# Mixing the third layer's weights in two steps of 32x128 row groups instead of four steps of 32x32 tiles

**Profiler page.** The page is one execution under the profiler, slowest core; times in us unless marked ns, Lnnn a source line. Parts: engine busy times, 40 slices in busy tenths (PEclk is TensorE's granted clock), DMA queues, the critical chain, the costliest instruction groups (busy, mean ns, idle before and its releaser), DMA issues.

```text
span 112.5 us, 3126 instructions
## 1 busy us (share of the span) xinstructions
PE 107.0 (95%) x905; PEld 73.6 (65%) x905; DVE 75.1 (67%) x230; ACT 49.9 (44%) x97; POOL 17.7 (16%) x90
## 2 busy tenths in 40 slices
PE   5999999999999999999999999899999999999980
PEld 4434444343896687677989999799999423455450
DVE  1465689999756968955645676767675457868651
ACT  4230422225483544464474767646642532633540
POOL 4000000004340220220222222222200131311000
PEclk9999999999999999999999999999999999999999
DMA  3899999991899997555998499999999999999211
GB/s 86 297 360 422 415 422 422 420 416 79 262 417 420 246 244 241 149 163 143 207 257 311 140 292 363 398 235 180 289 397 401 396 403 402 402 395 360 65 47 47
DMA packets 15024, 32.64 MB, mean 290 GB/s; under 512 B 1920, under 2 KB 7072, under 8 KB 15008
## 3 DMA queue, kind: packets, MB, share of 16 engines
q1 hardware_dynamic: 15008, 32.46, 86.4%
HBM read 29.83 MB, written 2.62 MB: 288 GB/s over the span
## 4 chain that ended last, share of the span: by engine, by line
PE 93%; ACT 2%; DVE 1%; issue 1%
PE pg L902 16%; PE py L917 15%; PE pu L908 14%; PE pg L1025 7%; PE py L881 6%; PE pg L871 6%; PE pu L874 5%; PE pm L943 4%; PE py L1049 3%; PE pu L838 3%; PE pu L1038 2%; PE pg L842 2%; PE py L849 2%; PE pm L1011 2%; PE pm L954 2%; PE py L845 2%
## 5 line engine op out<-in xcount | busy, mean ns | idle before, releaser
L439 ACT COPY wt<-expert_sb 128x512 f32 x36 | 21.7, 618 | 12.0 <-PE pu L908 7.2
L396 POOL COPY xg<-x 128x32 f32 x72 | 12.3, 215 | 66.3 <-PE pu L908 40.9
L902 PEld LDWEIGHTS pg<-xg,wt 128*128 128x128 f32 x144 | 17.6, 192 | 5.5 <-issue 5.5
L902 PE MATMUL pg<-xg,wt 128*128 128x128 f32 x144 | 19.7, 280 | 0.5 <-issue 0.5
L708 DVE TENSOR_TENSOR hb<-pu,gl 128x512 f32<-128x512 f32 x18 | 12.4, 692 | 10.4 <-PE pu L908 6.5
L917 PE MATMUL py<-hb,wt 128*128 128x128 f32 x144 | 19.2, 276 | 0.0
L908 PE MATMUL pu<-xg,wt 128*128 128x128 f32 x144 | 19.0, 275 | 0.0
L725 DVE SCALAR_TENSOR_TENSOR x<-py,wslot,x 128x32 f32 x72 | 13.1, 245 | 7.2 <-PE py L917 6.0
L917 PEld LDWEIGHTS py<-hb,wt 128*128 128x128 f32 x144 | 17.5, 192 | 0.2
L908 PEld LDWEIGHTS pu<-xg,wt 128*128 128x128 f32 x144 | 17.5, 192 | 0.0
L452 ACT ACTIVATE gl<-pg 128x512 f32<-128x512 f32 x18 | 10.7, 597 | 10.6 <-PE pg L902 10.4
(11 more groups left out here) (154 smaller groups left out, 114.3 us busy)
## 6 DMA issues: line engine op xcount, KB each, us to landing
expert_sb<-expert_dram SPq DMA_DIRECT2D x8, 768.0 KB, 12.8
arena<-l3w_dram SPq DMA_DIRECT2D x16, 384.0 KB, 7.7
expert_sb<-l3w_dram SPq DMA_DIRECT2D x12, 384.0 KB, 11.8
arena<-expert_dram SPq DMA_DIRECT2D x4, 768.0 KB, 7.5
b<-l3b_dram SPq DMA_DIRECT2D x32, 80.0 KB, 3.2
mix_dram<-arena SPq DMA_DIRECT2D x16, 128.0 KB, 4.1
wmix<-mix_dram SPq DMA_DIRECT2D x4, 512.0 KB, 8.5
more_w<-l3w_dram SPq DMA_DIRECT2D x3, 384.0 KB, 9.7
```

The costliest lines, as they stand in the source:

```text
L396: nc.gpsimd.tensor_copy(xg[u][:, j * S:(j + 1) * S], x1[:, ds(offs[u * GB + j], S)]).then_inc(xg_ready[u], 1)
L439: return nc.scalar.copy(wt[u][:, lo:lo + I1], exw[:, ds(e, 1), lo:lo + I1].rearrange("p o n -> p (o n)"))
L902: last = mm(pg[u][:, c * TT:(c + 1) * TT], wt[u][:, c * P:(c + 1) * P], xg[u][:], start=True, stop=True)
```

**Old kernel.**

| | before |
|---|---|
| time, median of three runs | 115.69 us (114.03 to 115.7) |
| time of the profiled execution | 114.33 us |
| its span on the chip | 112.5 us |
| PE busy | 107.0 us (95% of the span) |
| DVE busy | 75.1 us (67%) |
| ACT busy | 49.9 us (44%) |
| DMA: bytes in all, mean rate | 32.64 MB, 290 GB/s |

**Reference program.**

```python
def layer0(x, w):  # LoRA, mixed by w
    return einsum('btc,oc->bto', x, W_base) + b_base + 2 * einsum('bter,eor,be->bto', h, Bs, w)
def layer1(x, w):  # 2 of 8 experts for each batch, and a shared one
    return sum(dense_w[:, e] * mlp(x, gate[e], up[e], down[e]) for e in range(8)) + mlp(x, shared)
def layer2(x, y):  # the mixing
    masked_w = weight * mask[None, :, :]
    w_bot = einsum('bg,got->bot', y, masked_w)
    return einsum('bnt,bot->bno', x, w_bot) + bias
def layer3(x, onehot):  # one expert for each batch
    e = argmax(onehot, axis=-1)
    return einsum('bsh,bdh->bsd', silu(up(x, e)) * gate(x, e), W_down[e]) + b_down[e]
x = x + layer0(x, c); x = x + layer1(x, c); x = x + layer2(x, c); x = x + layer3(x, c)
```

**Change tried.** The four steps after tiles 0 to 3 become two, numbered by the tiles 3 and 6. A step takes all four row groups (32 rows each) with the full 128 columns of conditions, one half of the columns of `lm`, and writes four banks: the two of `py` and the two of `pm`, in place of the two of `pm`. The down products of the tiles around a step are moved behind it and wait for the copies out of `py`. SyncE writes the planes of one row group at a time, after all biases but the last quarter, and all four reads of `wmix` stand behind the first eight loads of the fourth layer's weights, where two stood before. The loose tile starts one pair later (`LOOSE` 3 in place of 2) and its parts lie at other places. The hunk of ScalarE, which reorders its GELUs and copies to fit, is cut.

```diff
@@ -37,9 +37,9 @@
 TS = S // GB
 QW = TS * D
 LATE = 2 * C1 - 1
-MIX_AT = (0, 1, 2, 3)
-LOOSE = 2
-LOOSE_ADD = 4
+MIX_AT = (3, 6)
+LOOSE = 3
+LOOSE_ADD = 6
 
 
 WARM = 3
@@ -327,18 +327,17 @@
                     sp.dma_start(w3(b, 0, W3), l3w_d[ds(e[b % (B // 4)], 1)].rearrange("o p n -> p (o n)")
                                  ).then_inc(in_w3[b // GB], 16)
 
-            def write_planes(pair_of_r):
-
-                sp.wait_ge(plane_ready, 4 * (pair_of_r + 1))
-                for r in range(2 * pair_of_r, 2 * pair_of_r + 2):
-                    for j in range(GB):
-                        t = r * S + j * TS
-                        sp.dma_start(mix_d[:, t:t + TS, :].rearrange("b t o -> b (t o)"),
-                                     planes[j * B:(j + 1) * B, r * QW:(r + 1) * QW]).then_inc(mix_out, 16)
-
-            def read_planes(pair_of_r):
-                sp.wait_ge(mix_out, 16 * 2 * GB * (pair_of_r + 1))
-                for r in range(2 * pair_of_r, 2 * pair_of_r + 2):
+            def write_planes(r):
+
+                sp.wait_ge(plane_ready, GB + r + 1)
+                for j in range(GB):
+                    t = r * S + j * TS
+                    sp.dma_start(mix_d[:, t:t + TS, :].rearrange("b t o -> b (t o)"),
+                                 planes[j * B:(j + 1) * B, r * QW:(r + 1) * QW]).then_inc(mix_out, 16)
+
+            def read_planes():
+                sp.wait_ge(mix_out, 16 * GB * GB)
+                for r in range(GB):
                     rows = slice(r * S, (r + 1) * S)
                     sp.dma_start(wmix[rows, :, :], mix_d[:, rows, :].rearrange("b t o -> t b o")).then_inc(in_mix, 16)
 
@@ -350,17 +349,15 @@
             for n, e in enumerate(load(sp, loose, tab_e[0:1, N1:N1 + GB], EXPERT)):
                 sp.dma_start(wl[:, n, :], expert_d[ds(e, 1)].rearrange("o p n -> p (o n)")).then_inc(in_loose, 16)
             sp.wait_ge(tab3_ready, 1)
-            for part in range(2):
+            for part in range(3):
                 load_biases(part, experts3(part))
-            write_planes(0)
-            load_biases(2, experts3(2))
-            read_planes(0)
-            write_planes(1)
+            for r in range(GB):
+                write_planes(r)
             load_biases(3, experts3(3))
             e = experts3(0)
             sp.wait_ge(yl_done, 1)
             load_weights(range(B // 4), e)
-            read_planes(1)
+            read_planes()
             sp.wait_ge(mix_done, 2 * GB)
             load_weights(range(B // 4, B // 2), experts3(1))
             e = experts3(2)
...
@@ -682,15 +685,16 @@
                                            wslot[:, S1 + j:S1 + j + 1], x2[:, ds(offs[j], S)],
                                            ALU.mult, ALU.add).then_inc(loose_added, 1)
 
-            def keep_planes(n):
-
-                dve.wait_ge(in_wide, 16)
-                dve.wait_ge(mix_done, 2 * n + 2)
-                for rr in range(2):
-                    r, half = n // 2 * 2 + rr, n % 2
-                    V.scalar_tensor_tensor(planes[:, r * QW + half * 512:r * QW + (half + 1) * 512], diag,
-                                           diag_at[:, 2 * r + half:2 * r + half + 1], pm[rr][:],
-                                           ALU.is_equal, ALU.add).then_inc(plane_ready, 1)
+            def keep_plane(k, r):
+
+                n = MIX_AT.index(k)
+                bank_ = (py[(k - 1) % 2], py[k % 2], pm[0], pm[1])[r]
+                if r == 0:
+                    dve.wait_ge(in_wide, 16)
+                dve.wait_ge(mix_done, GB * n + r + 1)
+                V.scalar_tensor_tensor(planes[:, r * QW + n * 512:r * QW + (n + 1) * 512], diag,
+                                       diag_at[:, 2 * r + n:2 * r + n + 1], bank_[:],
+                                       ALU.is_equal, ALU.add).then_inc(plane_ready, 1)
 
             regs = registers(dve, "row", 2 * ROW1)
             even_odd = (regs[0:ROW1], regs[ROW1:])
@@ -748,21 +752,36 @@
                     dve.wait_ge(wslot_ready, 1)
                 if i < LAST1:
                     dve.load(even_odd[1 - i % 2], row(i + 1))
-                add_blocks(0, i, r[0:GB])
-                if i < LAST1:
+                if 2 * i + 1 in MIX_AT:
+                    keep_plane(2 * i + 1, 0)
+                    keep_plane(2 * i + 1, 1)
                     copy_gate(1, i + 1, r[2 * GB])
-                    if 2 * i in MIX_AT:
-                        keep_planes(MIX_AT.index(2 * i))
-                    if i == LOOSE:
-                        dve.wait_ge(gll_ready, 1)
-                        dve.wait_ge(ul_done, 1)
-                        V.tensor_tensor(hl, pm[1][:], gll, ALU.mult).then_inc(hl_ready, 1)
+                    keep_plane(2 * i + 1, 2)
+                    add_blocks(0, i, r[0:GB])
                     mult(0, i + 1)
-                add_blocks(1, i, r[GB:2 * GB])
-                if i < LAST1 - 1:
+                else:
+                    add_blocks(0, i, r[0:GB])
+                    if i < LAST1:
+                        copy_gate(1, i + 1, r[2 * GB])
+                        if 2 * i in MIX_AT:
+                            keep_plane(2 * i, 3)
+                        mult(0, i + 1)
+                if 2 * i + 2 in MIX_AT:
+                    keep_plane(2 * i + 2, 0)
+                    keep_plane(2 * i + 2, 1)
                     copy_gate(0, i + 2, r[2 * GB + 1])
+                    keep_plane(2 * i + 2, 2)
+                    add_blocks(1, i, r[GB:2 * GB])
+                else:
+                    add_blocks(1, i, r[GB:2 * GB])
+                    if i < LAST1 - 1:
+                        copy_gate(0, i + 2, r[2 * GB + 1])
                 if 2 * i + 1 in MIX_AT:
-                    keep_planes(MIX_AT.index(2 * i + 1))
+                    keep_plane(2 * i + 1, 3)
+                if i == LOOSE:
+                    dve.wait_ge(gll_ready, 1)
+                    dve.wait_ge(ul_done, 1)
+                    V.tensor_tensor(hl, pm[1][:], gll, ALU.mult).then_inc(hl_ready, 1)
                 if i == LOOSE + 2:
                     dve.load(loose, tab_off[0:1, S1:SA])
                 if i == LOOSE_ADD:
@@ -927,29 +946,28 @@
                 pe.wait_ge(wrow_ready, 1)
                 mm(pm[1][:, 0:SA], ones[:], wrow[:], start=True, stop=True).then_inc(wslot_done, 1)
 
-            def mix(n):
-
+            def mix(k):
+
+                n = MIX_AT.index(k)
                 if n == 0:
                     pe.wait_ge(in_wide, 16)
                     pe.wait_ge(masked, 2)
                     pe.wait_ge(tabs_ready, TABLES)
                     pe.wait_ge(wslot_ready, 1)
                 else:
-                    pe.wait_ge(plane_ready, 2 * n)
-                for j in range(GB):
-                    for rr in range(2):
-                        r, half = n // 2 * 2 + rr, n % 2
-                        rows = slice(r * S, (r + 1) * S)
-                        last = mm(pm[rr][j * B:(j + 1) * B, :], cond_mix[rows, j * B:(j + 1) * B],
-                                  lm[rows, half * 512:(half + 1) * 512], start=True, stop=True)
-                        if j == GB - 1:
-                            last.then_inc(mix_done, 1)
+                    pe.wait_ge(plane_ready, GB * n)
+                for tile in (k - 3, k - 2):
+                    pe.wait_ge(y_added[tile % 2], (tile // 2 + 1) * GB)
+                for r, bank_ in enumerate((py[(k - 1) % 2], py[k % 2], pm[0], pm[1])):
+                    rows = slice(r * S, (r + 1) * S)
+                    mm(bank_[:], cond_mix[rows, :], lm[rows, n * 512:(n + 1) * 512], start=True, stop=True
+                       ).then_inc(mix_done, 1)
 
             def loose_gate_up():
                 pe.wait_ge(in_loose, 16 * GB)
                 pe.wait_ge(xl_ready, GB)
-                pe.wait_ge(plane_ready, 2 * GB)
-                for lo, bank_, done in ((0, pm[0], gl_done), (I1, pm[1], ul_done)):
+                for n, (lo, bank_, done) in enumerate(((0, pm[0], gl_done), (I1, pm[1], ul_done))):
+                    pe.wait_ge(plane_ready, 2 * GB - 1 + n)
                     for j in range(GB):
                         last = mm(bank_[j * S:(j + 1) * S, :], xl[:, j * S:(j + 1) * S], wl[:, j, lo:lo + I1],
                                   start=True, stop=True)
@@ -975,24 +993,38 @@
                 nc.tensor.transpose(pm[1][:, P:2 * P], yl, eye).then_inc(ytl_done, 1)
 
             for i in range(LAST1):
-                gate_up(1, i)
+                if 2 * i not in MIX_AT:
+                    gate_up(1, i)
                 if i == 0:
                     slot_weights()
-                down(0, i)
-                if 2 * i in MIX_AT:
-                    mix(MIX_AT.index(2 * i))
+                if 2 * i + 1 in MIX_AT:
+                    mix(2 * i + 1)
+                    gate_up(0, i + 1)
+                    pe.wait_ge(plane_ready, GB * MIX_AT.index(2 * i + 1) + 1)
+                    down(0, i)
```

(52 more changed lines are left out.)

**After the run.** Run time went up by 7.1%.

The change makes the kernel slower: 123.07 us (median of 6 runs, 122.71 to 124.83) against 115.55 us for the kernel before, run beside it; ratio 1.071 (95% interval 1.065 to 1.077). The profiled execution took 122.96 us with a span of 121.0 us, 8.5 us more than before.

A forecast was written before the change was run, and what follows sets the result against it. TensorE bounds the mixing (2 us saved), but the full DMA stream sets the end: last weights at 104.3 + 6 + 2 = 112.3 us, 6.4 us past 105.95, taken as 5 us; likeliest 120.5 us, range 116.5 to 122.5 us.

The forecast's parts named there:

- A step of the mixing still takes about 1 us, and two fewer save about 2 us.: Mixing on TensorE: a new step takes about 1 us if its four row groups run side by side; saves about 2 us.
- That gain is lost behind the transfers.: End of the kernel: TensorE's 2 us gain is lost in the wait for the last weights.
- Two more reads cost the stream 6 us.: Weight stream: all four mixed-weight reads now stand in it; 1.05 MB more at 176 GB/s, about 6 us.
- Its later start costs 2 us.: SyncE's queue: plane writes wait for the second step, moving the first weights from 63.93 to about 66 us, 2 us.
- Last weights at 112.3 us.: End of the weight stream: 104.3 us before, plus 6 us of reads and 2 us of later start.
- The slack of 1.6 us ahead of the last group: Before the change: stream ends about 104.3 us, last group needing it starts at 105.95 us, about 1.6 us slack.
- 6.4 us later, ... I take 5 us.: Last group: weights at 112.3 us against its 105.95 us start give 6.4 us delay; 5 us was taken.
- The discount for an overlap of the reads with the late start: Weight stream: delay is less than 6.4 us if reads overlap the late start; 5 us taken.
- The tail stays 6.6 us.: After the last group's start: not stated in the prediction; time to the end of the span unchanged at 6.6 us.
- The strongest other way, reads that cost little when bunched,: Weight stream: bunched reads cost little, weights arrive in time, TensorE's 2 us stay, 113.5 us; faster by over 2%: 0.14.

**Why the prediction was wrong.**

The main cause is the one that the prediction named: the end is set by the weights of the fourth layer, and the change puts two more reads of the mixed weights into the stream of their transfers and starts that stream later. The kernel before with those two things alone, all four reads behind the first eight weight loads and the first weights issued at 65.1 us, took 121.56 us against 114.8 (1.055, interval 1.044 to 1.066). The reads are dear, in the main, because each fills only 32 of the 128 partitions: the changed kernel with its four reads cut so that each fills all of them moved 298 GB/s in place of 183 from 76 to 86 us, and took 117.81 us against 123.07; with long rows from DRAM into the same 32 partitions it was 194 GB/s and 122.2 us. Without two of the four reads, which leaves out a part of the mixing, it took 118.01 us.

- **A step of the mixing still takes about 1 us, and two fewer save about 2 us.** Right, and too small: a step takes 1.07 us, and TensorE ended the second layer 3.0 us earlier. Four steps of 1.02 us against two of 1.07 us are 1.9 us; the first group after a step is also slower, 1.09 us against 0.89 us in the chain before, which is saved twice (0.4 us), and a gap of 0.50 us that the chain before shows at 72.2 us is gone. The Trainium skill, "TensorEngine Tiling (Array Packing)", Key Properties, says that tiles run independently and that a change of tiling mode drains TensorE. The step's four products, which take 0.59 to 0.69 us each and 1.07 us together, and the slower group behind it agree with both.
- **That gain is lost behind the transfers.** Right: TensorE waited 4.2 us for the mixed weights and 3.8 us for weights of the fourth layer. The first of these waits did not set the end, for later groups waited again: with the reads issued earlier it vanished, and the last group of the fourth layer's products, which needs the last weights, gained only 2.8 us.
- **Two more reads cost the stream 6 us.** About right: from the issue of the first weights to the landing of the last the stream was 41.3 us long before and 47.9 us after, 6.6 us more; with the two reads moved in the kernel before and nothing else changed it was 48.1 us. Taken out of the changed kernel, though, two reads gave back only 4.3 us, and where the other 2.3 us come from stays open. (The weights among which the reads stand are the fourth layer's, not the third's.)
- **Its later start costs 2 us.** Too large: the first weights were issued 1.0 us later. The reason was right: the last copy into the planes ended at 56.17 us, over 7 us behind the products of the second step (48.98 us), the last writes and biases came behind it, and then the weights, at 64.94 us. VectorE made that copy late, behind other work of its own, though the prediction saw time for the copies there.
- **Last weights at 112.3 us.** They landed at 112.8 us, and that the sum came so near is in part luck. The last load landed at 105.2 us before, not at 104.3 us, which was read from a rate; the reads cost 6.6 us and not 6, and the start 1.0 us and not 2. The slack of 1.6 us ahead of the last group was 0.7 us.
- **"6.4 us later, ... I take 5 us."** This step failed. The discount for an overlap of the reads with the late start had no row behind it: the last group was 7.0 us later.
- **The tail stays 6.6 us.** This was the silent assumption, and it failed too: from the last group to the end of the span were 8.2 us in the profiled execution, since the clock that was 1.00 to the end before fell to 0.50. The waits alone do not explain that: the kernel before with late reads, all together, waited 1.7, 1.9 and 2.0 us ahead of its last three groups, longer than the changed kernel, and kept its clock and a tail of 6.6 us. 115.55 + 7.0 + 1.6 = 124.1 us, 1 us above the measured 123.07; the profiled execution before, 114.33 us, lay 1.2 us below the median. Products put into the waits kept the clock at 1.00 there in the profiled execution (tail 7.1 us), but the median, 122.86 us, did not show it, so the 1.6 us are read from the trace and not shown by a run.
- **The strongest other way, reads that cost little when bunched,** did not come: while they ran, the full DMA engines moved 183 GB/s.

What of the 7.1% lies beyond the 5.5% of SyncE's queue stays open: the intervals meet, and the slower tail of the changed kernel is the likeliest part of it.

**What to carry to other kernels.**

A change that shortens the busiest engine also moves what other queues wait for: follow each transfer that the diff moves to the stream that it now stands in, and ask whether that stream has room to its end. Where all reads of a stage stand together in a full stream, cut them so that each fills all partitions (here 298 GB/s in place of 183). Read the slack of the last arrival from its landing and not from a rate. And when the sum gives a delay for it, don't discount it without a row, and leave room in the range for what a busy engine's clock may lose behind the new wait.

**What the runs showed of the hardware.**

- Transfers into 32 partitions slowed a full queue. While the four reads ran, the DMA engines' busy share was 1.23 and they moved 183 GB/s; with 16 KB rows instead of 512 B pieces into the same partitions 194 GB/s; with the 512 B pieces spread over 128 partitions 298 GB/s, in the same window of 10 us. The Trainium skill, "SBUF — State Buffer", section "Door 1: The DMA port swizzle", says that partitions 0 to 31 reach 8 of the 16 ports and gives 189 GB/s for a transfer of 1 MiB into them; the 183 GB/s here, with reads of 0.5 MB, agree with that, and here the slow rate also holds up the weights behind. Why the reads into 128 partitions stay under the 400 GB/s of the weights was not tried.
- The clock did not fall at every wait. In the changed kernel TensorE waited 2.0 and 1.4 us ahead of its last two groups and the clock went to 0.50 (110 to 115 us); the kernel before with the moved reads and the late start waited 1.9 and 2.0 us there, and in its profiled execution the clock stayed at 1.00 from 108 to 119 us. Why it fell in the one and not in the other stays open.
